# When the load of s for four outputs of the down product is issued

**Trace summary.** How to read it: one execution, slowest core, us unless ns; L and a number is a source line. 1 busy time by engine, 2 the same in 40 slices (tenths; PEclk the granted TensorE clock), 3 DMA queues, 4 the chain that set the end, 5 groups by cost and what they waited for, 6 DMA issues and landing times.

```text
span 3013.2 us, 40873 instructions; the slowest of 8 cores (2988.5 to 3013.2 us)
## 1 busy us (share of the span) xinstructions
PE 2908.7 (97%) x14496; PEld 1315.8 (44%) x14496; DVE 2665.3 (88%) x2594; ACT 2145.1 (71%) x2127; POOL 474.8 (16%) x680
## 2 busy tenths in 40 slices
PE   5799899999999999999999999999999998998999
PEld 2344344444444444444444444444444443443444
DVE  4799889999999999999999999999998997997922
ACT  5789788898899889888788888874444544554411
POOL 0010011111111111111111111112221221221210
PEclk9999999999999999999999999999999999999999
DMA  8666467777766677666666665579899899989675
GB/s 238 218 181 182 123 164 196 180 187 174 173 171 165 155 169 175 162 150 148 147 139 154 140 155 144 136 239 274 247 271 306 246 271 302 258 235 320 194 222 200
DMA packets 242439, 595.77 MB, mean 198 GB/s; under 512 B 19648, under 2 KB 111808, under 8 KB 226752
## 3 DMA queue, kind: packets, MB, share of 16 engines
q0 software_dynamic: 97056, 400.09, 52.0%
q1 hardware_dynamic: 144464, 192.97, 20.6%
q10 hardware_dynamic: 720, 0.10, 0.0%
HBM read 225.05 MB, written 83.89 MB: 103 GB/s over the span
## 4 chain that ended last, share of the span: by engine, by line
PE 80%; DMA 8%; ACT 6%; DVE 4%; issue 3%; SPq 1%; DVEq 0%; ACTq 0%; POOLq 0%
PE pb L1001 26%; PE pb L1003 26%; PE pb L1037 22%; DMA fin<-s_d 3%; PE pb L1071 3%; DMA y_fm<-fin 2%; ACT E_b L650 2%; PE pb L1051 2%; PE pb L994 1%; DVE E_b L826 1%; DVE E_b L817 1%; DMA fuse_d<-gs 1%; DVE z L834 0%; DMA wring<-wgu_pk 0%; ACT us L615 0%
## 5 line engine op out<-in xcount | busy, mean ns | idle before, releaser
L1001 PE MATMUL pb<-xn,wring 128*128 128x512 bf16 x4096 | 1564.2, 382 | 3.5 <-ACT us L615 1.4
L1003 PE MATMUL pb<-xn,wring 128*128 128x512 bf16 x4096 | 1563.1, 382 | 0.0
L650 ACT ACTIVATE E_b<-E_b 128x4096 bf16<-128x4096 bf16 x256 | 924.0, 3609 | 45.3 <-DVE E_b L826 44.6
L1001 PEld LDWEIGHTS pb<-xn,wring 128*128 128x128 bf16 x4096 | 401.3, 98 | 497.2 <-issue 56.8
L1003 PEld LDWEIGHTS pb<-xn,wring 128*128 128x128 bf16 x4096 | 402.3, 98 | 449.3 <-issue 8.5
L817 DVE TENSOR_TENSOR E_b<-qkv 128x4096 bf16<-128x4096 bf16 x256 | 585.1, 2285 | 11.1 <-PE pb L1071 10.8
L874 DVE TENSOR_TENSOR E_b<-E_b,u_b 128x4096 bf16<-128x4096 bf16 x256 | 585.1, 2286 | 0.1
L826 DVE TENSOR_TENSOR E_b<-E_b,smax 128x4096 bf16<-128x4096 bf16 x256 | 585.1, 2285 | 0.1
L1037 PE MATMUL pb<-xn,wring 128*128 128x512 bf16 x2320 | 521.8, 382 | 0.0
L1037 PE MATMUL pb<-xn,wqkv_b 128*128 128x512 bf16 x1776 | 398.2, 380 | 1.6 <-ACT us L615 1.6
L834 DVE TENSOR_TENSOR z<-E_b 128x2048 bf16<-128x2048 bf16 x256 | 312.4, 1220 | 83.5 <-ACT E_b L650 83.5
(11 more groups left out here) (68 smaller groups left out, 1743.8 us busy)
## 6 DMA issues: line engine op xcount, KB each, us to landing
E_b<-E_b POOLq DMA_DIRECT2D x328, 512.0 KB, 5.8
wring<-wgu_pk POOLq DMA_DIRECT2D x88, 1024.0 KB, 5.6
wring<-wd_pk POOLq DMA_DIRECT2D x145, 512.0 KB, 5.3
wqkv_b<-wd_pk POOLq DMA_DIRECT2D x111, 512.0 KB, 5.8
fuse_d<-gs SPq DMA_DIRECT2D x128, 256.0 KB, 5.0
xn<-fuse_d SPq DMA_DIRECT2D x16, 2048.0 KB, 14.4
qkv<-qkv_d SPq DMA_DIRECT2D x124, 256.0 KB, 6.8
qkv_d<-fin SPq DMA_DIRECT2D x48, 512.0 KB, 5.6
```

Source lines behind the costliest of these rows:

```text
L650: e.activation(ev, ev, AF.Exp)._wait_ge(v_msub, t + 1).then_inc(a_exp, 1)
L1001: e.matmul(pb[2 * (u % 2)][:, 0:TT], wring[:, w + c * 128:w + (c + 1) * 128], rv, start=(c == 0), stop=(c == CH - 1))
L1003: o = e.matmul(pb[2 * (u % 2) + 1][:, 0:TT], wring[:, w + (CH + c) * 128:w + (CH + c + 1) * 128], rv, start=(c == 0), stop=(c == CH - 1))
```

**Timings so far.**

| what | before |
|---|---|
| time, median of 3 (lowest, highest) | 3010.47 us (3008.93, 3119.94) |
| the profiled execution, its own time | 3014.74 us |
| its span, slowest of 8 cores (fastest) | 3013.2 us (2988.5) |
| TensorE busy | 2908.7 us, 97% |
| VectorE busy | 2665.3 us, 88% |
| ScalarE busy | 2145.1 us, 71% |
| chain that ended last: PE, DMA, ACT, DVE | 80%, 8%, 6%, 4% |
| of it, DMA fin<-s_d | 3% |

**Task.**

```python
xn  = layernorm(x)                                    # 16384 tokens x 2048
qkv = einsum('nlck,cki->nlci', xn, Wqkv) + bqkv       # per head, 32 heads of 64
attn = softmax(einsum('nlcd,nled->nldce', q, k) / 8, axis=-1)
ctx = einsum('nldcm,nlcd->nldm', attn, v)
s   = ctx.transpose(0, 1, 3, 2) @ Wout + bout
fuse = silu((xn @ w_gate) * s_gate) * ((xn @ w_up) * s_up)   # 2048 -> 8192, int8 weights
g   = silu((fuse @ w_down) * s_down)                         # 8192 -> 2048
return x + s * g
```

**Modification.**

`load_sfin(gr)`, and with `gr == 0` the first four loads of x, are issued at block 2 of the sixteen instead of at block 12. In program order they now stand behind the store of output `4 * (gr - 1)` and the load of x that follows it, ahead of the other three stores, and in the last group of a token tile ahead of all four `load_fuse` (blocks 3, 7, 11 and 15) instead of behind three of them. The waits inside `load_sfin` stay: VectorE must be through with group `gr - 2`, and s of the token tile must be in HBM.

```diff
                     if jg == 3 and b0 % 4 == 3 and tt < 3:
                         load_fuse(tt + 1, q)
                     gr = b0 // 16
-                    if b0 % 16 == 12 and gr < 12:
+                    if b0 % 16 == 2 and gr < 12:
                         if gr == 0:
                             for n in range(4):
                                 load_xfin(n)
                         load_sfin(gr)
                     if b0 % 16 in (1, 2, 3, 4) and b0 >= 16:
                         n = 4 * (gr - 1) + b0 % 16 - 1
                         if n < 48:
                             store_y(n)
                         if n + 4 < 48:
                             load_xfin(n + 4)
```

**After the run.** Faster: a run takes 1.1% less time than it did.

| what | before | after |
|---|---|---|
| time, median | 3009.79 us (4 runs) | 2978.18 us (4 runs) |
| ratio of the times | | 0.9891, 95% interval 0.9873 to 0.9908 |
| profiled execution, span of the slowest core | 3013.2 us | 2976.6 us |
| spans of the eight cores | 2988.5 to 3013.2 us | 2967.7 to 2976.6 us |
| TensorE busy | 2908.7 us | 2900.2 us |

The kernel became 1.1% faster, 31.6 us by the medians. Ratios here compare undisturbed executions; some medians of the experiments were drawn up by disturbed ones, so for those the lowest time or the range of the undisturbed ones is given.

A forecast was written before the change was run, and what follows sets the result against it. The prediction took TensorE to set the down stage's time, with stops for VectorE at three token-tile boundaries. Its terms, -31.9 - 5 + 3 = -34 us, led from 3010 to 2976 us, 8 times in 10 between 2962 and 3004 us.

The forecast's parts named there:

- TensorE's stops: Down stage, three token-tile boundaries: TensorE's 31.9 us of idling for VectorE before the `sums` products would go.
- The slower clock after each stop: Down stage, after TensorE's idle times: an estimated 5 us of slower matmuls would go too.
- most of the lowered clock falls into the idle time: Three down-stage stretches with granted clock 0.95, 0.91 and 0.85: most of that lowering was said to fall while TensorE idles.
- New small waits: Crowded DMA queue: loads of k, q, weights or products may show as small new waits, some 3 us added.
- The base: The whole kernel's time before the change, 3010 us, from which the forecast subtracted its gains.
- The time of the issue: SyncE's queue: load of s would go out near 2220 us, about 30 us earlier, before the first product load.
- The way to the other side: SyncE held by the early load's wait; TensorE stops 14.4 us for products at each of three boundaries, about 3054 us.

**Why the prediction was right, and where a term was off.**

**The main cause.** The kernel became faster because the load of s no longer stands in SyncE's queue behind two loads of the next token tile's products, 4 MB in all. With the load moved to block 2 only in the three groups of blocks that end a token tile, the kernel took 2978.58 and 2980.16 us, as with the whole change (2978.18 us); with it moved only in the nine other groups, 3011.94 and 3016.89 us, no faster than before (3007.94 to 3013.98 us). With the load put at block 6 of those three groups, still ahead of the 4 MB but later than at block 2, the kernel took 2980.50 to 2983.91 us. In that run one core issued a load of s 458.7 us after a store that both kernels issue shortly before the down product, and 458.4 us after it in the kernel before, so at the same time; it landed after 7.1 us ahead of the product loads and after 26.7 us behind them. With one of the two product loads ahead of it the load of s landed after 22.2 us in the median of 24, with both after 31.4 us, with none after 8.0 us.

**TensorE's stops, 31.9 us foreseen.** This step held: on the core that was slowest before, the 31.9 us of TensorE's waits for VectorE are all gone. The chain is that of the forecast: the late load held VectorE at the product with s, the third halving (the sum that the attention's `sums` products read) stood behind it in VectorE's order, and TensorE stood at its next `sums` product.

**The slower clock after each stop, 5 us foreseen.** On the same core the granted clock was 0.50 (1.2 GHz) from 2290.50 to 2293.00 us and 0.54 in the next 3.00 us, after TensorE had stood for 6.76 us; from 2296.00 us it was 1.00 (2.4 GHz). Weighed with the clock, what was lost is 2.50 x 0.50 + 3.00 x 0.46 = 2.6 us. The second stop cost 4.02 x 0.34 = 1.4 us and the third 2.40 x 0.50 + 2.00 x 0.42 = 2.0 us, 6.0 us in all, where 5 were foreseen. The forecast also said that most of the lowered clock falls into the idle time: in the three stretches it read, 70.00 x 0.05 + 60.00 x 0.09 + 45.00 x 0.15 = 15.7 us were lost to the clock, 6.0 of them after the stops. So that held in sum, but not at the first stop, with 2.6 of 3.5 us after it. The rows of the kernel before (stretch, its length, busy us of TensorE, its weight loads, VectorE, ScalarE and GpSimd, then granted clock, DMA share, GB/s):

```profile
2290.50:2293.00 2.50, 2.47 (x9) 1.17 (x10) 2.36 (x6) 0.59 (x2) 0.00 (x0) 0.50 1.04 292
2293.00:2296.00 3.00, 3.00 (x9) 1.16 (x8) 3.00 (x3) 0.00 (x0) 0.53 (x1) 0.54 0.82 286
...
2531.98:2536.00 4.02, 4.02 (x16) 1.69 (x18) 4.02 (x3) 0.59 (x2) 0.00 (x0) 0.66 0.99 366
...
2786.60:2789.00 2.40, 2.40 (x9) 1.12 (x10) 2.40 (x3) 0.59 (x2) 0.00 (x0) 0.50 0.45 183
2789.00:2791.00 2.00, 2.00 (x7) 0.70 (x6) 2.00 (x2) 0.08 (x1) 0.00 (x0) 0.58 0.05 17
```

**New small waits, 3 us foreseen.** This term was mis-sized: at most 0.6 us of new waits of TensorE for a transfer is seen in the down stage on any core.

**Why the total came close all the same.** With the right terms the forecast's sum would have been 3010 - 31.9 - 6.0 + 0.6 = 2973 us; measured was 2978.18 us. The base was the other error: the waits were read in an execution that itself took 3014.74 us, and taken off the median of 3010 us. From its own time they come out: 3014.74 - 37.9 = 2976.8 us, and the profiled execution after took 2978.10 us. The 3 us for small waits stood in for most of this difference by luck. The gain of 31.6 us by the medians is smaller than the 36.6 us between the two profiled executions (3014.74 to 2978.10 us) for the same reason.

Core by core, the stops and the clock account for the gain. From the store of the products that stands shortly before the down product to the end, the slowest core before (core 2) took 985.4 us and takes 948.2 us, 37.2 us less, beside 31.9 + 6.0 = 37.9 us of stops and clock. Its whole span shrank by 41.0 us (3013.2 to 2972.2), as it came to that store 3.8 us earlier in the execution after, at 2024.00 in place of 2027.77 us, where the change does nothing. Core 7 had 19.7 us of stops before and took 24.4 us less from that store on, but came to the store 5.1 us later (2028.64 in place of 2023.50 us) and is now the slowest, with 2976.6 us.

**The time of the issue, about 2220 us foreseen.** It went out at 2210.62 us on core 2, also ahead of the first product load. The rows of the kernel before would have given a closer value: SyncE passed the new place between a load of x at 2214.41 us and a store of y at 2214.83 us. The ten blocks of lead were not needed as such: with the load at block 6 the kernel kept nearly all of the gain.

**The way to the other side**, that the wait inside the early load would hold SyncE back and TensorE would then stand for the products, did not come about: after the load of s, the next store followed at 2212.01 us, 1.39 us later, and no core shows TensorE waiting for a product load. At the three ends the program itself rules it out: the store of y that stands ahead of the load waits for VectorE's count `8 * (gr - 1) + 2`, the load only for `8 * (gr - 1)`, and s of that token tile had been loaded from already for the group before.

The Trainium skill, in "DMA: Bandwidth & Descriptors", section "Queues, rings and completion order", says that on each transfer engine "descriptors are consumed in ring order". The landing times of 26.7 and 7.1 us, behind and ahead of the product loads at the same time of issue, agree. In its section "Rules for kernel authors" the same page advises to issue a DMA early and to wait on its semaphore late; the change agrees with that, and the run with the load at block 6 shows that here it was enough to be ahead of the large loads.

**What to carry to other kernels.**

When an engine waits for a load, look at what the same queue issued just ahead of it, not only at when it was issued: a small load with an early deadline (here 512 KB) belongs ahead of large ones with a late deadline (here 2 MB each). A program order that looks spaced out (blocks 7, 11 and 12 of sixteen) can go out in one bunch, when the issuing engine has stood for something else; the timeline of the issuing engine shows this and the source doesn't. A gain that is read in one profiled execution belongs to that execution's own time (here 3014.74 us), not to the median of the others; and read it on each core, since the slowest core after may be another one.

**What the runs showed of the hardware that was not expected.**

A stop of TensorE of 6.76 us cost more than its length: the matmuls after it ran at a granted clock of 0.50 to 0.54 for 5.5 us, 2.6 us of lost work. The second stop, of 10.75 us, cost 1.4 us in this way and the third, of 14.36 us, 2.0 us: on this core a longer stop did not cost more.

Eight cores that run the same program differ in what they lose to such a bunch: TensorE stood 16.5 us for VectorE on core 3 and 31.9 us on core 2 in one execution, and from the store of the products that each issues shortly before its down product to the end they took 966.8 to 985.4 us. With the load of s ahead of the bunch all eight take 947.1 to 948.2 us for it, 1.1 us apart. The 8.9 us by which their spans still differ (2967.7 to 2976.6 us) are about the 8.1 us by which they come to that store at different times (2020.50 to 2028.64 us). What sets how much a core lost before was not tested.
